# Turning gathered rows: VectorE blocks and a trip over DRAM instead of four TensorE transposes per tile

## The chip, the core and the metric

The kernel runs on one core of a Trainium2 chip. Its engines are TensorE (PE; its weight loads are shown as PEld), VectorE (DVE), ScalarE (ACT), GpSimd (POOL) and SyncE (SP). They run side by side, each through its own list of instructions in order, and they wait for each other on semaphores. DMA queues are started by SP, ACT and POOL; 16 DMA engines move the data. The metric is the device time of one execution in microseconds (us).

## What is computed

One block of cross-attention and one mixture-of-experts layer, over 64 sequences of 128 rows of width 512. Only the second half matters here. Cut to that:

```python
logits = xf @ router_w.T                       # xf: 8192 x 512, E = 8 experts
topk_vals, topk_idx = jax.lax.top_k(logits, 2)
topk_w = jax.nn.softmax(topk_vals, axis=-1)
...
gate, up = jnp.split(x_sorted @ w1[e].T, 2)    # 512 -> 2 x 352, per expert
y2 = (silu(gate) * up) @ w2[e].T               # 352 -> 512
y = (y2[inv] * exp_w[:, None]).reshape(T, 2, h).sum(axis=1)
```

Every product is made with operands that are split in a high and a low part, so that it takes three matmuls (high x high, high x low, low x high).

## The kernel before

The kernel has two attention passes (8 heads each), and then the expert stage, which takes the last quarter. In the attention passes all five engines work on units of one sequence and four heads. One habit of them matters here: q and k have to be turned (rows to columns), and this is done without TensorE. DVE transposes the 32x32 blocks of a 128x512 tile (L1000), SP stores the tile to DRAM (`send`, L552) and loads it back in four DMAs that put each block to its place (`fetch`, L560).

The expert stage runs over 135 tiles of 128 rows. A tile is a piece of one expert's list of (token, weight) pairs. The loop over tiles is written out eight tiles per round (META = 8). No scheduler is at work: each engine has a function `tile(t, it, n)` and goes through it in that order.

- **ACT** loads the list entries of a tile five tiles ahead (`entries`, L1244), applies Silu to the gate product (L1258), copies the transposed rows out of PSUM as the high part xgT_h (`rows_out`, L1249), and copies the transposed hidden values (L1263, L1264).
- **POOL** gathers the rows of a tile from DRAM with an indirect DMA (`gather`, L1210), three tiles ahead, and adds the results to the output with an indirect DMA that accumulates (`scatter`, L1220), two tiles behind. A scatter waits until the one before has landed (semaphore `added`).
- **PE** for tile t: turns the hidden values of tile t-1 (`hidden_in`, L1348, three transposes), makes the gate and up products of tile t into ps_g and ps_u (`first`, 12 matmuls each), turns the gathered rows of tile t+1 into ps_xt (`rows_in`, L1320, four transposes), and makes the output product of tile t-1 into ps_y (`second`, 9 matmuls).
- **DVE** multiplies gate and up (hid, L1290), makes the low part of the turned rows (`rows_rest`, xgT_l, L1274), scales the output rows by their weights (`weigh`, yw, L1281), and makes the low part of the turned hidden values (L1297).
- **SP** loads the experts' weights into three slots, one DMA after another, as slots come free (L1193).

xgT_h and xgT_l exist once, so rows_out of tile t+1 waits until the up products of tile t are done (`u_mm`), and the gate products of tile t+1 wait for rows_rest (`xt_lo`). The lines L1310, L1311 and L1312 are the three matmuls of the helper `three`, for whichever product.

Of the kernel before, what the change touches and what calls it, by code (L numbers as in the profile page):

```python
# [28 lines left out]
P = 128  # L29
# [31 lines left out]
def rounds(eng, body, n):  # L61

    body(0)
    body(1)
    with eng.Fori(2, n - 1) as i:
        body(i)
    body(n - 1)
# [26 lines left out]
def build(nc, x, ctxT, Wq, Wk, Wv, Wo, gq, gk, router_w, w1T, w2T, out):  # L94
# [26 lines left out]
    q_moved, k_moved = (nc.dram_tensor(f"{n}_moved", (2, P, 512), F32).ap() for n in "qk")  # L121
# [4 lines left out]
    with ExitStack() as keep:  # L126
# [46 lines left out]
        with ExitStack() as att:  # L173
# [209 lines left out]
            def attention_pass(ctx, pass_, route):  # L383
# [92 lines left out]
                c_hi, c_split, p_scaled = sems("c_hi c_split p_scaled")  # L476

                ew_here, ew_hi, ew_lo, ew_stored = sems("ew_here ew_hi ew_lo ew_stored")
# [32 lines left out]
                def _(sp):  # L511
# [14 lines left out]
                    def load_c(q):  # L526
                        wait(sp, c_split, q.b - 1)
# [42 lines left out]
                    def load_ew(it):  # L570
                        wait(sp, ew_lo, it)
                        sp.dma_start(ew_in[:, 0:EW], ew_piece(ew_src, it)).then_inc(ew_here, 16)

                    def store_ew(it):
                        sp.wait_ge(ew_hi, it + 1)
                        sp.wait_ge(ew_lo, it + 1)
                        for part, buf in zip(ew_dst, (ew_h, ew_l)):
                            sp.dma_start(ew_piece(part, it), buf[:, 0:EW].bitcast(F32)).then_inc(ew_stored, 16)
# [74 lines left out]
                def _(pe):  # L653
# [31 lines left out]
                    def unit(u, it, n):  # L685
# [3 lines left out]
                        if there(u):  # L689

                            wait(pe, c_split, here.b + 1)
# [396 lines left out]
                def _(pool):  # L1088
                    pool.wait_ge(setup_done, SETUP)

                    def split_c(q):
                        pool.wait_ge(c_here[q.s], (q.before + 1) * 16)
                        wait(pool, v_mm, q.b * 2 - 2)
                        nc.gpsimd.tensor_tensor(cT_h[:, q.s, :, :], c_in[:, q.s, :, :], one[:, :, :].broadcast_to([P, NCC, P]),
                                                ALU.mult).then_inc(c_hi, 1)
                        pool.wait_ge(c_hi, q.b + 1)
                        nc.gpsimd.tensor_tensor(cT_l[:, q.s, :, :], c_in[:, q.s, :, :],
                                                cT_h[:, q.s, :, :].bitcast(F32), ALU.subtract).then_inc(c_split, 1)
# [3 lines left out]
                    def unit(u, it, n):  # L1102
# [20 lines left out]
                        if n == 1 and there(u):  # L1123
                            pool.wait_ge(ew_here, (it + 1) * 16)
                            wait(pool, ew_stored, it * 32)
                            nc.gpsimd.tensor_tensor(ew_h[:, 0:EW], ew_in[:, 0:EW], one[:, 0, :].broadcast_to([P, EW]),
                                                    ALU.mult).then_inc(ew_hi, 1)
                        if n == 2 and there(u):
                            pool.wait_ge(ew_hi, it + 1)
                            nc.gpsimd.tensor_tensor(ew_l[:, 0:EW], ew_in[:, 0:EW], ew_h[:, 0:EW].bitcast(F32),  # L1130
                                                    ALU.subtract).then_inc(ew_lo, 1)
# [7 lines left out]
        with ExitStack() as ctx:  # L1139
# [11 lines left out]
            AHEAD = META - 3  # L1151
            meta = sb("meta", [P, META, 2], U32)
            ROWS_IN = 4
# [5 lines left out]
            yw = sb("yw", [P, ROWS_IN, DIM])  # L1159
            ps_g, ps_u, ps_xt, ps_ht, ps_y2 = (bank(n) for n in ("ps_g", "ps_u", "ps_xt", "ps_ht", "ps_y2"))  # L1160

            meta_here, xg_here = sems(" ".join(f"meta{i}" for i in range(META))), sems("xg0 xg1 xg2 xg3")
            added, = sems("added")
            xg_clear, = sems("xg_clear")
            xt_mm, g_mm, u_mm, ht_mm, y_mm = sems("xt_mm g_mm u_mm ht_mm y_mm")
# [33 lines left out]
            def _(pool):  # L1199
# [6 lines left out]
                def gather(t, it, k):  # L1206
                    n = k % META
                    pool.wait_ge(meta_here[n], (it + k // META + 1) * 16)
                    wait(pool, xt_mm, t - ROWS_IN + 1)
                    pool.indirect_dma_start(  # L1210
                        out=xg[:, n % ROWS_IN, :], out_offset=None, in_=xn2_rows[:, :],
                        in_offset=bass.IndirectOffsetOnAxis(ap=meta[:, n, 0:1], axis=0),
                        bounds_check=t + (T - 1), oob_is_err=False).then_inc(xg_here[n % ROWS_IN], 16)

                def scatter(t, k):
# [6 lines left out]
                        in_=yw[:, n % ROWS_IN, :], in_offset=None, bounds_check=t * 2 + (T - 1), oob_is_err=False,  # L1222
                        compute_op=ALU.add).then_inc(added, 16)

                for t in range(ROWS_IN - 1):
# [12 lines left out]
            def _(act):  # L1238
# [14 lines left out]
                rows_out(0)  # L1253

                def tile(t, it, n):
# [3 lines left out]
                    if there(t + 1):  # L1259
                        rows_out(t + 1)  # L1260
# [10 lines left out]
            def _(dve):  # L1271
                def rows_rest(t):
                    wait(dve, xt_hi, t + 1)
                    nc.vector.tensor_tensor(xgT_l[:, :], ps_xt[:, :], xgT_h[:, :].bitcast(F32), ALU.subtract  # L1274
                                            ).then_inc(xt_lo, 1)

                def weigh(t, n):

                    wait(dve, y_mm, t + 2)
                    wait(dve, added, (t - ROWS_IN + 1) * 16)  # L1280
                    nc.vector.tensor_scalar(yw[:, n % ROWS_IN, :], ps_y2[:, :], meta[:, n % META, 1:2].bitcast(F32), None,  # L1281
                                            ALU.mult).then_inc(yw_done, 1)

                rows_rest(0)

                def tile(t, it, n):
# [4 lines left out]
                    if there(t + 1):  # L1291
                        rows_rest(t + 1)
# [11 lines left out]
            def _(pe):  # L1304
# [9 lines left out]

                def rows_in(t, it, k):
                    n = k % META
                    pe.wait_ge(xg_here[n % ROWS_IN], (it * (META // ROWS_IN) + k // ROWS_IN + 1) * 16)
                    wait(pe, xt_lo, t)
                    for i in range(NXC):
                        mm = pe.transpose(ps_xt[:, i * P:(i + 1) * P], xg[:, n % ROWS_IN, i * P:(i + 1) * P], ident[:, :])  # L1320
                    mm.then_inc(xt_mm, 1)
# [29 lines left out]
                rows_in(0, 0, 0)  # L1351

                def tile(t, it, n):
# [8 lines left out]
                    if there(t + 1):  # L1362
                        rows_in(t + 1, it, n + 1)
# [34 lines left out]
```

## Time and profile before

| what | value |
|---|---|
| time, median of 3 runs | 3763.83 us (3759.4 to 3764.71) |
| profiled execution, its own time | 3765.74 us |
| its span, first to last instruction | 3764.0 us |
| PE busy | 3652.9 us, 97% |
| DVE busy | 2242.0 us, 60% |
| ACT busy | 2254.3 us, 60% |
| POOL busy | 1103.8 us, 29% |
| DMA, mean over the span | 166 GB/s |

Busy shares are averages over stages with different limits. The attention passes take the time to about 2820 us; the expert stage begins at about 2831 us, when ACT issues the first list entries, and its last output product ends near 3756 us. Matmuls are pipelined, so that the distance between the starts of two of them says more than the length that is shown for one.

### The profile page before, as it was taken

How to read it: one execution, taken by the hardware profiler on the slowest of the kernel's cores; microseconds unless marked ns; L12 is line 12 of the kernel's file. 1: busy time of each engine (PE TensorE's matmuls, PEld its weight loads, DVE VectorE, ACT ScalarE, POOL GpSimd, SP SyncE). 2: the span in 40 equal slices, each digit the busy share in tenths (PEclk: the TensorE clock that was granted, in tenths of full speed). 3: DMA queues.
4: the chain of work that ended last, by engine and by line, in shares of the span. 5: the costliest groups of instructions: out<-in, count | busy, mean ns of one | idle time of the engine just before them, and what ended most of it. 6: DMA issues, size and time to landing. Idle time of an engine off the chain costs nothing. (4 is left out here: it accounts for less than half of the span.)

```text
span 3764.0 us, 83734 instructions
## 1 busy us (share of the span) xinstructions
PE 3652.9 (97%) x20132; PEld 3169.3 (84%) x20133; DVE 2242.0 (60%) x7065; ACT 2254.3 (60%) x9436; POOL 1103.8 (29%) x1054
## 2 busy tenths in 40 slices
PE   7999999999999997999999999999978999999999
PEld 5888888888888875888888888888867999999998
DVE  5555555555555445888888888888883333333333
ACT  6777777777777766777777777777752222222222
POOL 2222222222222211233333333333323333333343
PEclk9999999999999998999999999999998999999999
DMA  6566665665666656555555555555555545555443
GB/s 212 190 192 194 188 192 190 192 195 186 192 190 193 194 172 196 169 184 182 177 184 180 185 174 180 179 186 178 179 178 146 130 84 114 122 119 114 85 73 54
DMA packets 600210, 623.15 MB, mean 166 GB/s; under 512 B 88399, under 2 KB 395599, under 8 KB 600016
## 3 DMA queue, kind: packets, MB, share of 16 engines
q1 hardware_dynamic: 546368, 554.95, 46.6%
q0 software_dynamic: 34336, 67.28, 9.8%
q10 hardware_dynamic: 19440, 0.15, 0.3%
q8 instruction: 29, 0.48, 0.1%
q14 instruction: 37, 0.30, 0.0%
HBM read 336.99 MB, written 288.76 MB: 166 GB/s over the span
## 5 line engine op out<-in xcount | busy, mean ns | idle before, releaser
L1111 POOL TENSOR_TENSOR p_sb<-p_sb,rden 128x512 f32<-128x512 f32 x256 | 267.0, 1043 | 1969.3 <-DVE rden L1050 1969.3
L833 ACT ACTIVATE p_sb<-ps_s,sbias,sscale 128x128 f32<-128x128 f32 x1024 | 455.6, 455 | 255.6 <-DVE sbias L1024 255.6
L659 PE MATMUL ps_q<-slots,xT_h 128*128 128x512 f32 x1024 | 411.7, 402 | 0.1
L659 PE MATMUL ps_y<-slots 128*128 128x512 f32 x1024 | 399.1, 390 | 9.5 <-DVE slots L1029 9.5
L660 PE MATMUL ps_q<-slots,xT_h 128*128 128x512 f32 x1024 | 399.8, 390 | 0.0
L661 PE MATMUL ps_q<-slots,xT_l 128*128 128x512 f32 x1024 | 399.5, 390 | 0.0
L661 PE MATMUL ps_y<-slots 128*128 128x512 f32 x1024 | 399.4, 390 | 0.0
L660 PE MATMUL ps_y<-slots 128*128 128x512 f32 x1024 | 398.4, 389 | 0.0
L861 ACT ACTIVATE pT<-ps_pt 128x512 f32<-128x512 f32 x256 | 153.2, 598 | 401.1 <-PE ps_pt L752 401.1
L1220 POOL DMA_INDIRECT out<-yw,meta x135 | 213.1, 1578 | 478.5 <-DVE yw L1281 445.1
L920 DVE SCALAR_TENSOR_TENSOR ln_room<-x_rows,w_raw 128x512 f32<-128x512 f32 x512 | 338.7, 689 | 2.3
L781 ACT ACTIVATE junk_act<-ps_k 128x128 f32<-128x128 f32 x1024 | 269.5, 278 | 51.7 <-PE ps_k L661 51.5
L710 PE MATMUL ps_s<-kT,qT 128*128 128x128 f32 x2048 | 272.9, 276 | 27.3 <-ACT qT L804 27.3
L842 ACT ACTIVATE k_sb<-ps_k,rs 128x128 f32<-128x128 f32 x1024 | 293.8, 384 | 6.1 <-DVE rs L886 6.1
L1290 DVE TENSOR_TENSOR hid<-ps_u,sg 128x352 f32<-128x352 f32 x135 | 70.8, 524 | 372.0 <-issue 330.5
L701 PEld LDWEIGHTS ps_o<-pT,v_sb 128*128 128x128 f32 x2048 | 267.2, 191 | 26.7 <-ACT pT L861 6.2
L781 ACT ACTIVATE junk_act<-ps_q 128x128 f32<-128x128 f32 x1024 | 281.1, 333 | 4.3 <-PE ps_q L661 4.3
L710 PEld LDWEIGHTS ps_s<-kT,qT 128*128 128x128 f32 x2048 | 250.8, 193 | 28.8 <-ACT qT L804 26.1
L701 PE MATMUL ps_o<-pT,v_sb 128*128 128x128 f32 x2048 | 270.2, 275 | 4.1 <-ACT pT L861 4.1
L1000 DVE STREAM_TRANSPOSE k_blocks<-k_sb 128x512 f32<-128x512 f32 x256 | 180.2, 704 | 138.1 <-ACT k_sb L842 137.8
L781 ACT ACTIVATION_READ_ACCUMULATOR junk_act<-ps_q 128x1 f32 x1024 | 260.3, 266 | 0.0
L1249 ACT ACTIVATE xgT_h<-ps_xt 128x512 fp32r<-128x512 f32 x135 | 80.9, 599 | 273.6 <-PE ps_xt L1320 273.6
(170 smaller groups left out, 9855.3 us busy)
## 6 DMA issues: line engine op xcount, KB each, us to landing
k_moved<-k_blocks SPq DMA_DIRECT2D x256, 256.0 KB, 3.0
q_moved<-q_blocks SPq DMA_DIRECT2D x256, 256.0 KB, 2.6
kT<-k_moved SPq DMA_DIRECT2D x1024, 64.0 KB, 2.0
q_parts<-q_moved SPq DMA_DIRECT2D x1024, 64.0 KB, 2.0
slots<-w_parts SPq DMA_DIRECT2D x64, 352.0 KB, 3.8
ln_room<-in_x SPq DMA_DIRECT2D x64, 256.0 KB, 2.8
c_in<-in_ctxT SPq DMA_DIRECT2D x128, 128.0 KB, 2.9
xT_parts<-xT_h SPq DMA_DIRECT2D x64, 256.0 KB, 2.1
```

The costliest lines, as they stand in the source:

```text
L659: pe.matmul(out_, a_h, b_h, start=start and i == 0, stop=False)
L660: pe.matmul(out_, a_h, b_l, start=False, stop=False)
L661: mm = pe.matmul(out_, a_l, b_h, start=False, stop=stop and i == len(terms) - 1)
L701: four(lambda c: pe.matmul(ps_o[:, c], v_sb[:, (n - 3) % VB, c], pT[:, c], start=True, stop=True)).then_inc(o_mm, 1)
L710: mm = pe.matmul(ps_s[:, h * P:(h + 1) * P].rearrange("p (i r) -> p i r", i=4), qT[:, h, :, :].rearrange("p i r -> p (i r)"), kT[:, m.s, : ...
L781: ins = nc.scalar.activation(junk_act[:, at + h, :], ps[:, h * P:(h + 1) * P], ACT.Square, accum_out=ss[:, at + h:at + h + 1])
L833: ins = nc.scalar.activation(p_sb[:, c], ps_s[:, c], ACT.Exp, bias=sbias[:, h:h + 1], scale=sscale[:, n % 2, h:h + 1], accum_out=den[:, h: ...
L842: ins = nc.scalar.activation(k_sb[:, c], ps_k[:, c], ACT.Copy, scale=rs[:, h:h + 1])
L920: ins = nc.vector.scalar_tensor_tensor(out=junk_dve[:, e % 4, :], in0=xn2[:, q.s, :], scalar=1.0, in1=rw_b[:, e, :], op0=ALU.mult, op1=ALU ...
L1000: return nc.vector.transpose(blocks, rows.rearrange("p (h j c) -> p h j c", h=4, j=4))
L1111: nc.gpsimd.tensor_tensor(heads4(p_sb[:, :]), heads4(p_sb[:, :]), over_heads(rden[:, :]), ALU.mult).then_inc(p_scaled, 1)
L1220: pool.indirect_dma_start(out=out[:, :], out_offset=bass.IndirectOffsetOnAxis(ap=meta[:, n, 0:1], axis=0), in_=yw[:, n % ROWS_IN, :], in_o ...
```

## The change

In the expert stage PE no longer turns the gathered rows; `rows_in` and ps_xt are gone. In their place:

- DVE transposes the 32x32 blocks of a gathered tile into x_blocks (`rows_turn`), three tiles ahead.
- ACT's queue stores x_blocks to a DRAM buffer x_moved (`send_x`, one DMA of 256 KB), and loads it back as x_parts with the blocks in their places (`fetch_x`, four DMAs of 64 KB), one tile later.
- ACT's copy to xgT_h and DVE's remainder xgT_l now read x_parts in SBUF instead of ps_xt in PSUM, and write with the two block axes exchanged.
- POOL gathers four tiles ahead instead of three, and issues the scatter of a tile step before its gather. A gather waits for DVE's turn (`x_turned`) instead of PE's transposes.

Besides, pairs of semaphores that count the two steps of one split are merged into one (`c_step` for c_hi and c_split, `ew_step` for ew_hi and ew_lo), and the loop helper takes the number of last rounds to write out (still one).

```diff
-            AHEAD = META - 3
+            AHEAD, GATHER, TURN = 5, 4, 3
...
+            x_blocks, x_parts = (sb(n, [P, 2, 4, 4, 32]) for n in ("x_blocks", "x_parts"))
-            ps_g, ps_u, ps_xt, ps_ht, ps_y2 = (bank(n) for n in ("ps_g", "ps_u", "ps_xt", "ps_ht", "ps_y2"))
+            ps_g, ps_u, ps_ht, ps_y2 = (bank(n) for n in ("ps_g", "ps_u", "ps_ht", "ps_y2"))
...
                 def tile(t, it, n):
-                    if there(t + ROWS_IN - 1):
-                        gather(t + ROWS_IN - 1, it, n + ROWS_IN - 1)
                     if there(t - 2):
                         scatter(t - 2, n - 2)
+                    if there(t + GATHER):
+                        gather(t + GATHER, it, n + GATHER)
...
-                def rows_out(t):
-                    wait(act, xt_mm, t + 1)
+                def rows_out(t, it, k):
+                    wait(act, x_here[k % 2], (it * (META // 2) + k // 2 + 1) * 64)
                     wait(act, u_mm, t)
-                    nc.scalar.activation(xgT_h[:, :], ps_xt[:, :], ACT.Copy).then_inc(xt_hi, 1)
+                    nc.scalar.activation(xgT_h.rearrange("p (c i r) -> p i c r", c=4, i=4), x_parts[:, k % 2, :, :, :],
+                                         ACT.Copy).then_inc(xt_hi, 1)
+
+                def send_x(t, k):
+                    wait(act, x_turned, t + 1)
+                    act.dma_start(x_moved[k % 2], x_blocks[:, k % 2, :, :, :].rearrange("p j c r -> p (j c r)")
+                                  ).then_inc(x_sent, 16)
+
+                def fetch_x(t, k):
+                    wait(act, x_sent, (t + 1) * 16)
+                    wait(act, xt_lo, t - 1)
+                    by_quadrant = x_moved[k % 2].rearrange("(i c) (j x) -> j c i x", i=4, j=4)
+                    for part in range(4):
+                        act.dma_start(x_parts[part * 32:part * 32 + 32, k % 2, :, :, :].rearrange("p i c r -> p i (c r)"),
+                                      by_quadrant[part]).then_inc(x_here[k % 2], 16)
...
-                rows_out(0)
+                send_x(0, 0)
+                fetch_x(0, 0)
+                send_x(1, 1)
+                fetch_x(1, 1)
+                rows_out(0, 0, 0)
+                send_x(2, 2)
...
                     if there(t + 1):
-                        rows_out(t + 1)
+                        rows_out(t + 1, it, n + 1)
+                    if there(t + TURN - 1):
+                        fetch_x(t + TURN - 1, n + TURN - 1)
+                    if there(t + TURN):
+                        send_x(t + TURN, n + TURN)
...
+                def rows_turn(t, it, k):
+                    dve.wait_ge(xg_here[k % ROWS_IN], (it * (META // ROWS_IN) + k // ROWS_IN + 1) * 16)
+                    wait(dve, x_sent, (t - 1) * 16)
+                    nc.vector.transpose(x_blocks[:, k % 2, :, :, :].rearrange("p j c r -> p c j r"),
+                                        xg[:, k % ROWS_IN, :].rearrange("p (c j d) -> p c j d", c=4, j=4)
+                                        ).then_inc(x_turned, 1)
...
                     if there(t + 1):
-                        rows_rest(t + 1)
+                        rows_rest(t + 1, n + 1)
+                    if there(t + TURN):
+                        rows_turn(t + TURN, it, n + TURN)
                     if there(t - 1):
                         weigh(t - 1, n - 1)
...
-                    if there(t + 1):
-                        rows_in(t + 1, it, n + 1)
                     if there(t - 1):
                         second(t - 1, s_before)
```

ACT, one tile in the first round of the expert stage, before (names in brackets are the semaphores that an instruction waits for):

```order
L1258 ACTIVATE sg<-ps_g 128x352 [waits hid_done_x,g_mm_x]
L1249 ACTIVATE xgT_h<-ps_xt 128x512 [waits u_mm_x,xt_mm_x]
L1263 ACTIVATE hidT_h<-ps_ht 128x256 [waits y_mm_x,ht_mm_x]
L1264 ACTIVATE hidT_h<-ps_ht 96x128
L1243 TENSOR_LOAD tile_plan
L1243 ISA x2
L1244 ISA
L1244 DMA meta<-lists 128x2
```

The same tile of ACT after the change:

```order
L1280 ACTIVATE sg<-ps_g 128x352 [waits hid_done_x,g_mm_x]
L1252 ACTIVATE xgT_h<-x_parts 128x4x4x32 [waits u_mm_x,xh0_x]
L1265 DMA x_parts<-x_moved 32x4x128 [waits xt_lo_x,x_sent_x]
L1265 DMA x_parts<-x_moved 32x4x128 x3
L1257 DMA x_moved<-x_blocks 128x512 [waits x_turned_x]
L1289 ACTIVATE hidT_h<-ps_ht 128x256 [waits y_mm_x,ht_mm_x]
L1290 ACTIVATE hidT_h<-ps_ht 96x128
L1246 TENSOR_LOAD tile_plan
L1246 ISA x2
L1247 ISA
L1247 DMA meta<-lists 128x2
```

Five DMA issues now stand between the copy to xgT_h and the copies to hidT_h, the first with a wait for an earlier send, the last with a wait for DVE's turn.

DVE, one tile after the change (before, the row of L1301 is missing and the remainder reads ps_xt):

```order
L1326 TENSOR_TENSOR hid<-ps_u,sg 128x352 [waits ht_mm_x,u_mm_x,silu_done_x]
L1308 TENSOR_TENSOR xgT_l<-x_parts,xgT_h 128x4x4x32 [waits xt_hi_x]
L1301 STREAM_TRANSPOSE x_blocks<-xg 128x4x4x32 [waits x_sent_x,xg0_x]
L1315 TENSOR_SCALAR yw<-ps_y,meta 128x512 [waits y_mm_x]
L1335 TENSOR_TENSOR hidT_l<-ps_ht,hidT_h 128x256 [waits ht_hi_x]
L1335 TENSOR_TENSOR hidT_l<-ps_ht,hidT_h 96x128
```

The turn of a tile three ahead stands between the remainder of the next tile and the scaling of the output rows of the tile before.

PE before, from the last up product of a tile to the first output product:

```order
L1312 MATMUL ps_u<-slots,xgT_l 128x352
L1320 MATMUL ps_xt<-ident,xg 128x128 [waits xt_lo_x,xg2_x]
L1320 MATMUL ps_xt<-ident,xg 128x128 x3
L1310 ISA [waits ht_lo_x]
L1310 MATMUL ps_y<-slots,hidT_h 128x512
```

And after, at the same place (the helper's lines are now L1348 to L1350):

```order
L1348 MATMUL ps_u<-slots,xgT_h 128x352
L1349 ISA
L1349 MATMUL ps_u<-slots,xgT_h 128x352
L1350 MATMUL ps_u<-slots,xgT_l 128x352
L1348 ISA [waits yw_done_x,ht_lo_x]
L1348 MATMUL ps_y<-slots,hidT_h 128x512
```

The four transposes and their wait for the gathered rows are gone; the output product follows the up product.

## Rows read from the trace of the kernel before

**Rows 1.** Stretches: length; busy PE, PEld, DVE, ACT, POOL; clock, DMA share, GB/s.
```profile
2850.00:3000.00 150.00, 150.00 (x893) 139.44 (x893) 57.04 (x111) 35.40 (x88) 56.62 (x44) 1.00 0.62 142
...
3500.00:3600.00 100.00, 100.00 (x595) 92.75 (x595) 38.76 (x75) 23.83 (x60) 38.55 (x30) 1.00 0.44 76
```

**Rows 2.** Chain that ended last: start, length, what; two neighbouring tiles.
```profile
3736.46 0.44 PE ps_xt L1320 x4
...
3743.20 0.44 PE ps_xt L1320 x4
```

**Rows 3.** Timeline of PE, last two tiles: start, length, engine, line, operation.
```profile
3742.87 0.33 PE L1312 MATMUL ps_u<-slots,xgT_l 128*128 x1
...
3743.71 0.39 PE L1311 MATMUL ps_y<-slots,hidT_h 128*128 x1
...
3749.60 0.32 PE L1312 MATMUL ps_u<-slots,xgT_l 128*128 x1
...
3749.99 0.39 PE L1311 MATMUL ps_y<-slots,hidT_h 128*128 x1
```

**Rows 4.** Timelines of PE, DVE and ACT along one tile; brackets: idle before, releaser.
```profile
3102.78 0.33 PE L1312 MATMUL ps_u<-slots,xgT_l 128*128 x1
...
3105.74 0.41 PE L1310 MATMUL ps_g<-slots,xgT_h 128*128 x1
...
3103.20 0.52 DVE L1290 TENSOR_TENSOR hid<-ps_u,sg 128x352 f32<-128x352 f32 x1 [2.72 <-issue]
3104.21 0.69 DVE L1274 TENSOR_TENSOR xgT_l<-ps_xt,xgT_h 128x512 fp32r<-128x512 f32 x1 [0.49 <-ACT xgT_h L1249]
3105.78 0.75 DVE L1281 TENSOR_SCALAR yw<-ps_y,meta 128x512 f32<-128x512 f32 x1 [0.88 <-PE ps_y L1312]
...
3103.58 0.60 ACT L1249 ACTIVATE xgT_h<-ps_xt 128x512 fp32r<-128x512 f32 x1 [1.90 <-PE ps_xt L1320]
3106.02 0.39 ACT L1263 ACTIVATE hidT_h<-ps_ht 128x256 fp32r<-128x256 f32 x1 [1.84 <-PE ps_ht L1348]
...
3107.95 0.47 ACT L1258 ACTIVATE sg<-ps_g 128x352 f32<-128x352 f32 x1 [1.39 <-PE ps_g L1312]
```

**Rows 5.** Attention's moves: SP timeline, line views (min/median/max ns), DMA from 100 to 2700 us.
```profile
1325.87 1.78 SPq L560 DMA_DIRECT2D kT<-k_moved  x4
...
L1000 DVE STREAM_TRANSPOSE k_blocks<-k_sb x256: 679/711/715, 21.7 to 2782.0; 128x512 f32<-128x512 f32 x128
...
L804 ACT ACTIVATE qT<-q_parts,gqk x256: 706/715/747, 44.6 to 2793.6; 128x512 f32<-128x512 f32 x128
...
q1 hardware_dynamic: 494988, 482.44, 58.6%
...
q_moved<-q_blocks SPq DMA_DIRECT2D x240, 256.0 KB, 2.6
...
DMA to landing us min/median/max: 1.8/2.0/8.9
```

**Rows 6.** Timeline of POOL, two scatters; the first one's landing; all scatters' landings.
```profile
3108.37 1.58 POOL L1220 DMA_INDIRECT out<-yw,meta  x1 [4.25 <-issue]
...
3114.36 1.58 POOL L1220 DMA_INDIRECT out<-yw,meta  x1 [3.05 <-DMA out<-yw,meta]
...
out<-yw,meta POOLq DMA_INDIRECT x1, 5.2
...
DMA to landing us min/median/max: 2.7/4.7/6.1
```

**Rows 7.** Timeline of PE, start of the expert stage.
```profile
2839.29 1.12 PE L1320 MATMUL ps_xt<-ident,xg 128*128 128x128 f32 x4 [9.74 <-DMA xg<-xn_rows,meta]
2842.02 0.65 PE L1310 MATMUL ps_g<-slots,xgT_h 128*128 x1 [1.61 <-DMA slots<-w_parts]
```

**Rows 8.** Timeline near the end of attention: a DVE product beside POOL's indirect DMA.
```profile
2816.93 1.38 POOL L1118 DMA_INDIRECT lists<-entry,pos_u  x1 [11.35 <-DVE token L974]
...
2816.79 0.68 DVE L920 SCALAR_TENSOR_TENSOR ln_room<-x_rows,w_raw 128x512 f32<-128x512 f32 x1
...
2817.40 0.69 DVE L920 SCALAR_TENSOR_TENSOR ln_room<-x_rows,w_raw 128x512 f32<-128x512 f32 x1
```

More of the change, by code:

```diff
@@ L58, in wait, with rounds @@
     eng.wait_ge(sem, value)
-def rounds(eng, body, n):
+def rounds(eng, body, n, last=1):
     body(0)
     body(1)
-    with eng.Fori(2, n - 1) as i:
+    with eng.Fori(2, n - last) as i:
         body(i)
-    body(n - 1)
+    for i in range(n - last, n):
+        body(i)
 class Seq:
@@ L120, in build @@
     xT_parts = nc.dram_tensor("xT_parts", (2, T, DIM), F32).ap()
-    q_moved, k_moved = (nc.dram_tensor(f"{n}_moved", (2, P, 512), F32).ap() for n in "qk")
+    q_moved, k_moved, x_moved = (nc.dram_tensor(f"{n}_moved", (2, P, 512), F32).ap() for n in "qkx")
     w1_parts = nc.dram_tensor("w1_parts", (2, E * DIM, I2), F32).ap()
@@ L474, in attention_pass @@
                     xn2_stored, entered = sems("xn2st0 xn2st1"), sems("ent0 ent1")
-                c_hi, c_split, p_scaled = sems("c_hi c_split p_scaled")
-                ew_here, ew_hi, ew_lo, ew_stored = sems("ew_here ew_hi ew_lo ew_stored")
+                c_step, p_scaled = sems("c_step p_scaled")
+                ew_here, ew_step, ew_stored = sems("ew_here ew_step ew_stored")
                 NORM, LN, ROUTE = 5, 4, 9
@@ L526, in load_c @@
                     def load_c(q):
-                        wait(sp, c_split, q.b - 1)
+                        wait(sp, c_step, (q.b - 1) * 2)
                         sp.dma_start(c_in[:, q.s, :, :],
@@ L570, in load_ew @@
                     def load_ew(it):
-                        wait(sp, ew_lo, it)
+                        wait(sp, ew_step, it * 2)
                         sp.dma_start(ew_in[:, 0:EW], ew_piece(ew_src, it)).then_inc(ew_here, 16)
                     def store_ew(it):
-                        sp.wait_ge(ew_hi, it + 1)
-                        sp.wait_ge(ew_lo, it + 1)
+                        sp.wait_ge(ew_step, (it + 1) * 2)
                         for part, buf in zip(ew_dst, (ew_h, ew_l)):
@@ L689, in unit @@
                         if there(u):
-                            wait(pe, c_split, here.b + 1)
+                            wait(pe, c_step, (here.b + 1) * 2)
                             weights(u, UP_TO_K)
@@ L1208, in gather @@
                     pool.wait_ge(meta_here[n], (it + k // META + 1) * 16)
-                    wait(pool, xt_mm, t - ROWS_IN + 1)
+                    wait(pool, x_turned, t - ROWS_IN + 1)
                     pool.indirect_dma_start(
@@ L1271, in _, with rows_rest @@
             def _(dve):
-                def rows_rest(t):
+                def rows_turn(t, it, k):
[4 more added lines that the diff above has]
+                                        ).then_inc(x_turned, 1)
+                def rows_rest(t, k):
                     wait(dve, xt_hi, t + 1)
-                    nc.vector.tensor_tensor(xgT_l[:, :], ps_xt[:, :], xgT_h[:, :].bitcast(F32), ALU.subtract
+                    by_tile = [a.rearrange("p (c i r) -> p i c r", c=4, i=4) for a in (xgT_l, xgT_h)]
+                    nc.vector.tensor_tensor(by_tile[0], x_parts[:, k % 2, :, :, :], by_tile[1].bitcast(F32), ALU.subtract
                                             ).then_inc(xt_lo, 1)
@@ L1279, in weigh @@
                     wait(dve, y_mm, t + 2)
-                    wait(dve, added, (t - ROWS_IN + 1) * 16)
-                    nc.vector.tensor_scalar(yw[:, n % ROWS_IN, :], ps_y2[:, :], meta[:, n % META, 1:2].bitcast(F32), None,
+                    wait(dve, added, (t - ROWS_OUT + 1) * 16)
+                    nc.vector.tensor_scalar(yw[:, n % ROWS_OUT, :], ps_y2[:, :], meta[:, n % META, 1:2].bitcast(F32), None,
                                             ALU.mult).then_inc(yw_done, 1)
-                rows_rest(0)
+                for t in range(TURN):
+                    rows_turn(t, 0, t)
+                rows_rest(0, 0)
                 def tile(t, it, n):
@@ L1313, in three @@
                     return mm
[L1315 to L1321, printed above, removed]
                 def slot(t):
@@ L1349, in hidden_in @@
                     mm.then_inc(ht_mm, 1)
-                rows_in(0, 0, 0)
                 def tile(t, it, n):
```

26 lines of the change are left out of this document (14 added, 12 removed).

## The prediction, made before the changed kernel was run

> **What bounds the kernel now.** I read the stretches first: where is TensorE the limit? In the expert stage (2850 to 3756 us) PE is busy for all of every window at a granted clock of 1.00, that is 2.4 GHz, while DVE, ACT and POOL are busy for 38, 24 and 38% of it [rows 1]. The chain of waits then says what the end is made of: PE instructions back to back, and among them, once per tile, the four transposes into ps_xt with 0.44 us [rows 2]. So time taken out of PE's row comes off the end, as long as nothing else needs more than PE's new period. The old period is the distance between two such pieces of the chain, 3743.20 - 3736.46 = 6.74 us [rows 2].
>
> **What the transposes are worth.** The last two tiles show PE with and without them. With them the second output product starts 3743.71 - 3742.87 = 0.84 us after the last up product has started; the last tile has none, and there it takes 3749.99 - 3749.60 = 0.39 us [rows 3]. Difference 0.45, the chain says 0.44; I take 0.445. The loop issues them for tiles 1 to 134: 134 x 0.445 = **59.6 us off**, and the new period is 6.74 - 0.445 = 6.29 us. Tile 0's own transposes stand ahead of the loop and come under the start, below.
>
> **What it adds, laid along one tile.** I put 0 at the end of the up products, 3102.78 + 0.33 = 3103.11. Before, DVE's hid starts at +0.09, ACT's copy of ps_xt at +0.47, DVE's remainder at +1.10 to +1.79, the next gate product at +2.63, and ACT's copy of hid's transposes at +2.91 [rows 4]. After, everything on PE past 0 comes 0.445 earlier: gate at +2.19, hid's transposes ready for ACT at +2.47, end of the next up products at +6.29.
> - **ACT's copy** now needs only the up products and old data, so it starts at +0.09. It reads SBUF and writes permuted; the row of that shape takes 0.715 us (attention's qT) [rows 5] and not 0.60 [rows 4]. Done at +0.81.
> - **DVE's remainder** keeps its shape: 0.69 us [rows 4], +0.85 to +1.54. PE wants it at +2.19: 0.6 us spare. This is the tightest cover, and if it were gone every microsecond past it would be PE's, 135 times.
> - **The fetch**: four DMA issues in SP's row take 1.78 us [rows 5]. On ACT they stand behind the copy: +0.81 to +2.59. The median landing of such moves is 2.0 us after issue [rows 5], the last at about +4.2; the next tile's copy asks for them at +6.38, so 2.2 us spare.
> - **DVE's turn**: 0.711 us, as in attention [rows 5], +1.6 to +2.3. Behind it stands the scaling of the output tile yw, which starts at +2.35 instead of +2.67 since PE is earlier too. The gather that the turn waits for is issued one tile further ahead than before, so that wait is met.
> - **The send** waits for the turn, and is issued at +2.6. It lands 2.6 us later [rows 5], at +5.2; the fetch that waits for it comes at +7.1: 1.9 us spare.
> - **What is queued behind the send on ACT**: the copies of hid's transposes, at about +3.0 instead of +2.91 [rows 4]. They are for output products that come only after the next gate and up products, at about +6.1. Then the list entries as now, and Silu, which PE makes ready at +4.40 (before +4.84) and which takes 0.47 us [rows 4]. From +4.9 to the next copy at +6.38 ACT has 1.5 us with nothing.
>
> So on PE's path the added work costs nothing. It is hidden by the 2.2 us of output products and turns that lie between the up products and the next gate product, and by the tiles of lead of the round trip.
>
> **POOL.** A scatter-add may start only when the one before has landed. In the pair where that wait shows, 3108.37 to 3114.36, the landing took 5.2 us and the start came 0.8 us after it [rows 6]; the median landing is 4.7 us [rows 6]. So the chain of scatters needs 4.7 + 0.8 = 5.5 us per tile: 1.2 spare before, 0.8 after. The swap of gather and scatter on POOL puts the gather into the time in which the scatter lands, and costs nothing.
>
> **DMA.** In attention the 16 engines were busy 58.6% of 2600 us for 482.44 MB [rows 5]: 50.5 us of one engine per MB. One tile's send and fetch are 0.524 MB, 26.5 us of one engine or 1.65 us of all 16, per 6.29 us: 26% more. Where expert weights stream in, the share goes from 0.62 to about 0.88, later from 0.44 to 0.70 [rows 1]. Busy, not full.
>
> The Trainium skill (DMA: Bandwidth & Descriptors, Issuing engines are not separate DMA queues) says that transfers started by any engine end up on the same 16 DMA engines and interleave; so ScalarE's queue does not keep this traffic away from the scatters. What that would do here is rival C. No run here shows it yet.
>
> **The start of the stage.** Before, the first gather's landing releases the transposes at 2839.29, and the first gate product starts at 2842.02 [rows 7]: 2.73 us. After, tile 0 goes turn 0.71, send 2.6, fetch 1.78, then on the same queue the send of tile 1, 2.6, its fetch 1.78, and only then the copy 0.72 and the remainder 0.69: 10.9 us, with some 0.8 us of handovers 11.7. So **+9 us**, once. The sends' landings have a minimum of 1.8 and a maximum of 8.9 us in that row [rows 5], which bounds it at +7.5 and about +21; gathers and weights are under way then, but few, and I stay near the median.
>
> **The merged semaphores** in the attention stages (c_step, ew_step) wait for the same events; nothing.
>
> **Sum.** -59.6 + 9 = -50.6 us. Against the profiled execution's 3765.74 us that is 3715; it lies 1.9 us above the median of 3763.83, and the same step from the median is 3713. I say **3714**.
>
> **Rivals.**
> A. PE stays the bound, as above: 3714, from 3711 (a start of +7.5 and the transposes at their 0.45), less the 0.2% of a measurement 3703, to 3726 (the start at its long end). Chance 0.71.
>
> B. The round trip comes late while weights stream in. Send and fetch have 2 us of cover, and the longest landing in attention was 8.9 us against 2.0 to 2.6 [rows 5]. If the half of the tiles at a share near 0.88 fell back to the old period, 67 x 0.445 = 30 us go: 3744. For it: a late send stops ACT's whole queue. Against: attention moves twice as many such blocks at 0.59. Chance 0.15.
>
> C. **Slower**: the scatter chain becomes the bound. It decides from a landing of 6.29 - 0.8 = 5.5 us, and the gain is gone, start included, at 5.87 (period 6.67). The new traffic holds the engines for 1.65 us per tile; if most of it falls into the scatters, the median 4.7 becomes the present maximum, 6.1 [rows 6], the period 6.9, and the stage 134 x (6.9 - 6.74) = 22 us longer, with the start 3797. For it: 0.8 us is little. Against: by the layout above the scatter is issued at about +3.9 and lands by +8.6, the send's data are through by +5.2, and the fetch's start at about +8. At a share of 0.62 the rows' median is where it is. Chance 0.09.
>
> D. The remainder on DVE is held up, because it now has two SBUF inputs (before, one of them lay in PSUM). POOL's indirect DMA instructions last up to 1.58 us [rows 6]; if one holds the remainder for 1.05 us, 0.6 us of cover go and 0.45 are lost, which is just what the transposes gave: 3714 + 59.6 = 3774; in four tiles of five 3762. Against: in the trace a DVE product with two SBUF inputs (L920) takes 0.69 us while an indirect DMA of POOL is under way [rows 8], no more than its neighbours. Chance 0.05, by half within 0.2%, by half slower.
>
> The Trainium skill (SBUF — State Buffer, Who interferes with whom) has the rule for D: an instruction of DVE with two SBUF inputs contends with one of GpSimd that reads SBUF, and one of them waits. By L920's row an indirect DMA does not count as such a one.
>
> That the change does not do what it says can be left aside: in its order of instructions PE has no ps_xt.
>
> **How the numbers follow.** Forecast A, 0.71. Range 3703 to 3752: all of A and the larger part of B, about 0.81; outside are C, most of D and B's worse end. A measurement of this kernel tells some 0.2% (7.5 us) from no change. Faster: A and nearly all of B, 0.85; same: half of D and B's end, 0.04; slower: C and half of D, 0.11.
>
> **What would show it.** In the changed profile PE should be 100% busy in the stage with a period of 6.29 us, the last up and the first output product 0.16 us apart in every tile, and the first gate product near 2851. ACT should have about 4.6 us of work and issues per tile, with no long wait for x_sent. For B, PE waits for xgT_l in the first 600 us of the stage and not later. For C, POOL's scatters wait mostly for the scatter before them, and DVE's yw for the scatters, with landings over 5.5 us. For D, the remainder is longer than 0.7 us where POOL is busy. The forecast is wrong if PE has gaps ahead of its gate products, or if the transposes' 0.44 us turns up in another product.

## The result and the profile after

The changed kernel takes 3741.62 us (3735.96 to 3746.34), the kernel before beside it 3763.96; the ratio is 0.9938, 95% interval 0.9926 to 0.995. So 22 us came off where 50 were forecast. The profiled execution took 3741.3 us, 24.4 less than that of before.

The stretches of [rows 1] in the changed kernel (length; busy PE, PEld, DVE, ACT, POOL; clock, DMA share, GB/s):

```profile
2850.00:3000.00 150.00, 142.38 (x785) 129.07 (x786) 67.42 (x129) 35.66 (x87) 53.10 (x41) 0.98 0.80 201
...
3500.00:3600.00 100.00, 100.00 (x575) 92.84 (x574) 50.77 (x96) 25.95 (x64) 44.79 (x32) 1.00 0.77 164
```

PE is full only in the second one. In the first, where expert weights stream in, it misses 7.6 of 150 us; before, it was full in both. The clock of 0.98 there belongs to the start and not to the loss: it was granted at 0.50 (1.2 GHz) from 2848 to 2854 us, after PE had stood for 23 us, at 0.86 to 2860, and at 1.00 (2.4 GHz) from then on. The chain near the end, against [rows 2]:

```profile
3714.97 0.33 PE ps_ht L1378 x3
...
3721.26 0.33 PE ps_ht L1378 x3
```

No ps_xt, and a period of 6.29 us. Now a tile in the quiet part, against [rows 4] (timelines of PE, ACT with its queue, DVE; brackets: idle before, releaser):

```profile
3605.58 0.32 PE L1350 MATMUL ps_u<-slots,xgT_l 128*128 x1
3605.74 0.39 PE L1348 MATMUL ps_y<-slots,hidT_h 128*128 x1
...
3608.09 0.41 PE L1348 MATMUL ps_g<-slots,xgT_h 128*128 x1
...
3601.73 0.38 ACTq L1257 DMA_DIRECT2D x_moved<-x_blocks  x1
...
3606.00 0.63 ACT L1252 ACTIVATE xgT_h<-x_parts 128x512 fp32r<-128x512 f32 x1 [1.52 <-PE ps_u L1350]
3606.14 1.78 ACTq L1265 DMA_DIRECT2D x_parts<-x_moved  x4
3608.02 0.38 ACTq L1257 DMA_DIRECT2D x_moved<-x_blocks  x1
3608.50 0.39 ACT L1289 ACTIVATE hidT_h<-ps_ht 128x256 fp32r<-128x256 f32 x1 [1.87 <-PE ps_ht L1378]
...
3606.66 0.69 DVE L1308 TENSOR_TENSOR xgT_l<-x_parts,xgT_h 128x512 fp32r<-128x512 f32 x1
3607.27 0.70 DVE L1301 STREAM_TRANSPOSE x_blocks<-xg 128x512 f32<-128x512 f32 x1
```

Up and output products stand 0.16 us apart, and the gate product comes 2.19 us after the up products' end at 3605.90, as laid out. ACT's queue issues the fetch at 3606.14, while the copy still runs (3606.00 to 3606.63); the prediction had put it behind the copy. One number to keep: a send is issued at 3601.73, and ACT wants it landed at 3606.14, when its fetch is due. **A send may take 4.41 us.**

A late tile, from the same three timelines and PE's:

```profile
2891.62 2.25 ACTq L1265 DMA_DIRECT2D x_parts<-x_moved  x4
...
2899.85 0.63 ACT L1252 ACTIVATE xgT_h<-x_parts 128x512 fp32r<-128x512 f32 x1 [3.72 <-DMA x_parts<-x_moved]
...
2900.51 0.69 DVE L1308 TENSOR_TENSOR xgT_l<-x_parts,xgT_h 128x512 fp32r<-128x512 f32 x1 [3.82 <-ACT xgT_h L1252]
...
2901.41 0.42 PE L1348 MATMUL ps_g<-slots,xgT_h 128*128 x1 [2.37 <-issue]
```

The fetch was issued by 2893.87, the copy could start only at 2899.85, remainder and gate product follow it, and PE stands for 2.37 us. The waits while weights stream and after, from 2855 to 3735 us (waiter, line, releaser: total us, times, longest):

```profile
POOL xg L1213 <- DMA meta<-lists: 189.9, 79, 26.0
...
ACT xgT_h L1252 <- DMA x_parts<-x_moved: 72.8, 47, 3.7
...
ACT hidT_h L1289 <- DVE x_blocks L1301: 59.0, 23, 4.6
```

From DVE's timeline I took the distances between the starts of hid. All tiles from about the 98th on have 6.29 us. The first 98 lose 25.6 us over that, in single tiles of up to 9.45. On PE the loss has two forms: 13.5 us between hid's transposes and the next gate product (**late remainder**: fetched blocks late), and 12.0 us between output products and hid's transposes (**late hid**: Silu late, since ACT's queue is held ahead of it by a fetch that waits for its send, or a send that waits for its turn). The first hid starts at 2856.66, 8.8 us later than before. Together: -134 x 0.445 + 25.6 + 8.8 = -25.2 us; measured were -24.4.

### The profile page after: what moved, and what is told of

It is laid out like the page before. It is cut to its first block and busy times, and to the rows that moved or that the text cites. A ratio compares the mean times of both kernels' runs of the same rounds, so it can differ in the third digit from the quotient of the medians.

```text
span 3739.5 us, 83773 instructions
## 1 busy us (share of the span) xinstructions
PE 3604.8 (96%) x19592; PEld 3112.2 (83%) x19593; DVE 2322.1 (62%) x7200; ACT 2258.4 (60%) x9436; POOL 1117.6 (30%) x1054
## 5 line engine op out<-in xcount | busy, mean ns | idle before, releaser
L710 PE MATMUL ps_s<-kT,qT 128*128 128x128 f32 x2048 | 272.7, 276 | 24.6 <-ACT qT L804 24.4
L1223 POOL DMA_INDIRECT out<-yw,meta x135 | 214.6, 1590 | 260.3 <-DMA out<-yw,meta 124.9
L1289 ACT ACTIVATE hidT_h<-ps_ht 128x256 fp32r<-128x256 f32 x135 | 52.0, 385 | 315.8 <-PE ps_ht L1378 178.8
```

The source lines that it names most:

```text
L710: mm = pe.matmul(ps_s[:, h * P:(h + 1) * P].rearrange("p (i r) -> p i r", i=4), qT[:, h, :, :].rearrange("p i r -> p (i r)"), kT[:, m.s, : ...
```

## The experiments

Theory at the outset: the round trip lands late while weights stream (rival B of the prediction). Rivals: the list entries are late; the scatters are the bound; the loss has nothing to do with the weights; the transposes were worth less than 60 us. "Excess" is the sum of the hid distances over the undisturbed one, of the profiled execution alone; times are medians of all executions.

### Is it the weights, is it the trip, what are the transposes worth

**Weights hardly stream** (e1).

```diff
-                        sp.dma_start(to, source).then_inc(w_here, 16)
+                        sp.dma_start(to[0:1, :], source[0:1, :]).then_inc(w_here, 16)
```

> Left out: of every expert weight load in the expert loop only one row of 128 is fetched, so the weights hardly stream (135 tiles, round trip and scatters unchanged). In the changed kernel every tile past about 3500 us, where the weights have ended, takes 6.29 us between two hids, and the 98 tiles before that together lose 26 us over that. Theory: the lateness comes from the weights' traffic, so that without it all tiles take 6.29 and the time is 3741.6 - 26 = about 3715 us. Rival 1, the first hundred tiles are slow for another reason (loop code, the distance between list entries, gather and turn): the tile periods keep their excess, 3735 to 3745. Rival 2, TensorE's clock (0.98 in those windows instead of 1.00) is the cause and not its result: the gaps on TensorE stay, time above 3735.

Measured: 3714.38 us, 0.9863 of before (0.9846 to 0.9879); excess none; PE is full, at a clock of 1.00, in this stretch and in the three of 200 us that follow it:

```profile
2860.00:3060.00 200.00, 200.00 (x1148) 185.66 (x1146) 101.30 (x191) 52.55 (x128) 88.17 (x65) 1.00 0.76 165
```

The whole loss hangs on the weights' traffic.

**Without the trip** (e2).

```diff
-                    wait(act, x_here[k % 2], (it * (META // 2) + k // 2 + 1) * 64)
+                    wait(act, x_turned, t + 1)
-    x_parts[:, k % 2, :, :, :], ACT.Copy)
+    x_blocks[:, k % 2, :, :, :], ACT.Copy)
-    (send_x and fetch_x, all calls)
```

(Shortened: DVE's remainder reads x_blocks too, and its turn waits for the remainder of two tiles before instead of for a send.)

> Left out: the move of the turned blocks over DRAM. ScalarE's copy and VectorE's remainder read the turned blocks directly; turn, gathers, list entries, scatters and weight streaming stay. Theory (send and fetch land too late): the wait on them is gone, also ScalarE's queue held by the send; tiles 6.29, 26 us come back, and of the start's 9 us some 7: 3741.6 - 26 - 7 = about 3708. Rival 1 (list entries late behind ScalarE's queue, and so gather and turn): the turn is late as before, 15 to 20 of the 26 us stay: 3725 to 3735. Rival 2 (the chain of scatters is the bound while weights stream): as rival 1, less what 20% less DMA traffic gives back: 3715 to 3735, with waits on yw in TensorE's or VectorE's row.

Measured: 3704.5 us, 0.9841 (0.9825 to 0.9858), no excess, first hid at 2842.92 instead of 2856.66:

```profile
2860.00:3060.00 200.00, 200.00 (x1146) 185.43 (x1145) 103.28 (x192) 52.07 (x127) 83.83 (x64) 1.00 0.64 132
```

With the weights still streaming, the loss is gone too. So it takes both, trip and weights. Late list entries are no cause that stands apart from the trip, since here they stayed 5 tiles ahead; nor are the scatters, nor their new place ahead of the gathers on POOL, which is kept here.

**Four transposes put back on PE** (e3), of a constant, into a spare bank, with the trip kept.

```diff
+                    if there(t + 1):
+                        for i in range(NXC):
+                            pe.transpose(ps_xt[:, i * P:(i + 1) * P], ident[:, :], ident[:, :])
```

> Added: four transposes per tile of a constant square into an unused bank at the place where they stood before, waiting for nothing, with the round trip kept. Theory (a latency that is fixed and some tenths of a us too long for a 6.29 us period): at 6.74 us per tile most of the lateness is covered again. Of the excess of each tile over 6.74 us in the changed kernel some 11 us remain at most: 3741.6 + 59.6 - 26 + (0 to 11) = 3775 to 3786. Rival (each late tile costs a fixed amount whatever TensorE does, as a clock or code-fetch loss would): 3741.6 + 59.6 = about 3801. Theory that transposes cost nothing on TensorE, so that their removal brought less than 60: below 3765.

Measured: 3777.35 us, 1.0025 (1.0015 to 1.0036); period 6.72, excess 4.8 us. The transposes cost what the prediction said (6.72 - 6.29 = 0.43 per tile), and at the longer period most of the lateness is covered: a fixed loss in each late tile would have left the 25.6 us as they were. It also shows the trip by itself to be a loss: with the transposes still paid for, the kernel is slower than before.

### Which landing is late

Each transfer (list entries to gather, send to fetch, fetch to copy) has one tile to land. I gave them a second tile, alone and together. (Gather to turn has one tile too, and kept it in every run.)

**Entries 7 ahead, loop of 16 tiles** (e4).

```diff
-            META = 8
-            AHEAD, GATHER, TURN = 5, 4, 3
+            META = 16
+            AHEAD, GATHER, TURN = 7, 4, 3
```

> List entries are asked for 7 tiles ahead instead of 5 (16 slots instead of 8, loop body of 16 tiles); gather, turn, send and fetch as in the changed kernel. Theory (send and fetch land late): GpSimd's waits for list entries (190 us in the changed kernel) nearly vanish but the time stays, 3735 to 3742. Rival (late list entries make the gather and so the turn late): 15 to 26 us come back, 3715 to 3727.

Measured: 3762.08 us, 0.9988 (0.9979 to 0.9998), against both theories. The waits for entries are gone, but four single tiles take 11.98, 15.03, 13.64 and 13.86 us, each where the loop of 16 jumps back: 29.5 us over the period. The other tiles kept an excess of 25.7, as in the changed kernel. At the first of them PE and then ACT stand without a releaser:

```profile
3172.99 0.80 PE L1378 MATMUL ps_ht<-ident,hid 128*128 128x128 f32 x3 [3.69 <-issue]
...
3178.79 0.47 ACT L1280 ACTIVATE sg<-ps_g 128x352 f32<-128x352 f32 x1 [4.41 <-issue]
```

and from 3150 to 3350 us the queue of instructions moves data which the 8-tile loop does not need there:

```profile
q8 instruction: 17, 0.28, 0.6%
```

The Trainium skill (Runtime: NRT & Kernel Launch, Instruction fetch mechanics) says that a branch to a place outside the small instruction window has to fetch it by DMA first; these rows fit that for a body of 16 tiles, and the runs with 8 and 10 show no such tiles. That the engines stood for the fetch of instructions is argued from this, not shown. The edit measured two things, so I repeated it with 10 tiles, which also needs five buffers of rows instead of four. All runs with 16 or 10 tiles write out the last two rounds instead of one.

**Entries 7 ahead, loop of 10 tiles** (e4b; as above with META = 10, ROWS_IN, ROWS_OUT = 5, 5).

> List entries asked for 7 tiles ahead instead of 5, now with a loop body of 10 tiles (10 slots; with a body of 16 tiles four jumps back cost 5.7 to 8.8 us each, 29 in all, which hid the answer). Theory (send and fetch land late): the list waits on GpSimd vanish, the time stays at that of the changed kernel within 5 us, as long as a jump back costs nothing at 10 tiles. Rival (late entries, so late gathers and turns): 10 to 20 us faster than the changed kernel. If the body of 10 tiles is too long as well: single periods of over 10 us at every tenth tile, and a time above the changed kernel's.

**The loop of 10 alone** (e10; META = 10, AHEAD, GATHER, TURN = 5, 4, 3).

> The changed kernel with nothing but the loop body of 10 tiles (and 5 buffers of rows instead of 4) that the leads needed; list entries 5 ahead, gather 4, turn 3 as in the changed kernel. If the lists' lead was what the run with entries 7 ahead gained: excess as in the changed kernel, 20 to 28 us, time within 4 us of it less the 2.7 us of the shorter period (6.27 instead of 6.29). If the loop body or the fifth buffer had brought that gain: excess of 10 to 15 us, time 8 to 13 below the changed kernel.

**Send led by one tile more** (e5b): AHEAD, GATHER, TURN = 6, 5, 4, fetches still 2 ahead, x_moved and x_parts with five slots.

> Gather, turn and send one tile earlier, fetch where it was: the send has two tiles to land in instead of one (list entries 6 ahead, gather 5, turn and send 4; body of 10 tiles). In the changed kernel TensorE loses 13.5 us where a gate product waits for the remainder (fetch late) and 12.0 us where hid's transposes wait for a late hid (ScalarE's queue held ahead of Silu). Theory S (the send's landing is what is late; it holds ScalarE at the fetch's wait, and so Silu and the fetch): most of the 26 us come back, 3718 to 3728. Theory F (the fetch's own landing is late): the 13.5 us stay, 3728 to 3740.

**Fetch led by one tile more** (e6b): the same, but

```diff
-                    if there(t + TURN - 1):
-                        fetch_x(t + TURN - 1, n + TURN - 1)
+                    if there(t + FETCH):
+                        fetch_x(t + FETCH, n + FETCH)
```

with FETCH = 3.

> As the kernel before this one, but the spare tile is given to the fetch: issued one tile earlier, its blocks wait one tile in a buffer of their own; the send has one tile as in the changed kernel. Theory S (the send's landing): the fetch's lateness is covered (13.5 us come back), ScalarE's queue is still held at the fetch's wait for the send, so the 12.0 us of late hids stay: 3725 to 3735. Theory F (the fetch's own landing): 13 us or more come back, the wait for the fetched blocks vanishes, and the time is below that of the run with the earlier send.

**Entries and send** (e7c): AHEAD, GATHER, TURN, FETCH = 7, 5, 4, 2.

> Both leads together: list entries 7 ahead, gather 5, turn and send 4, fetch 2 (two tiles between entries and gather, two between send and fetch), and at the start the second send ahead of the first fetch. If late sends and late list entries are the two causes, each behind about half of the 26 us: excess 0 to 6 us, waits for list entries and for fetched blocks almost gone, first hid at about 2853 (3 to 4 us earlier than with the send's lead alone), time 3708 to 3715. If one cause stands behind both (traffic as such): no better than the better of the two alone, 3720 or more.

**All three** (e12): 8, 6, 5, 3. **Send and fetch** (e7b): 7, 6, 5, 3. **Entries and fetch** (e13): 7, 5, 4, 3.

> All three leads at once: list entries 8 ahead, gather 6, turn and send 5, fetch 3 (two tiles each for entries, send and fetch); body of 10 tiles; the second send ahead of the first fetch at the start. With entries and send led, TensorE lost 15.7 us where gate products wait for the remainder (fetched blocks late) and only 1.3 us to late hids. Theory (three landings, each too long for a lead of one tile while weights stream): both losses fall below 4 us together, the waits for fetched blocks vanish, 3708 to 3718. Rival (traffic as such; leads only move the loss to the transfer that comes last): 10 us or more stay as gaps somewhere, 3722 to 3732. A risk of its own: entries 8 ahead wait for the landing of the scatter two tiles back, in ScalarE's queue; if that holds ScalarE, late hids of over 10 us come back.

> As the kernel before this one, but list entries only 7 ahead, one tile before their gather as in the changed kernel (send and fetch have two tiles each). If late entries count by themselves, through late gathers and turns that hold ScalarE's queue at the send: late hids of 5 to 12 us as in the run with the send's lead alone (7.2 us), waits of ScalarE for turned blocks near 100 us, 3715 to 3728. If send and fetch were all: below 3715, equal to the kernel with all three.

> Entries two tiles before their gather and fetch two tiles before its copy, but the send only one tile before its fetch (entries 7 ahead, gather 5, turn and send 4, fetch 3). If the send's landing counts by itself, holding ScalarE at the fetch's wait: late hids of 4 to 10 us stay, late remainders below 5, 3716 to 3728. If entries and fetch were all: below 3715.

Measured; the last two columns are the two forms of loss on PE:

| second tile for | median us | of before (95%) | excess | late remainder | late hid |
|---|---|---|---|---|---|
| none (changed kernel) | 3741.62 | 0.9938 (0.9926-0.995) | 25.6 | 13.5 | 12.0 |
| none, again | 3736.58 | 0.9929 (0.9913-0.9946) | 23.9 | 11.0 | 11.2 |
| none, third time | 3738.94 | 0.9938 (0.9917-0.9958) | 18.7 | 10.4 | 8.8 |
| none, loop of 10 | 3741.61 | 0.9941 (0.9924-0.9958) | 26.9 | 13.4 | 12.4 |
| entries | 3730.73 | 0.9922 (0.9905-0.9938) | 13.8 | 9.0 | 4.4 |
| send | 3724.39 | 0.9897 (0.9881-0.9914) | 13.2 | 5.4 | 7.2 |
| fetch | 3745.15 | 0.9952 (0.9936-0.9969) | 25.9 | 4.6 | 18.3 |
| entries, send | 3728.74 | 0.9904 (0.9888-0.9921) | 16.5 | 15.7 | 1.3 |
| send, fetch | 3722.83 | 0.9881 (0.9865-0.9898) | 16.4 | 3.9 | 10.8 |
| entries, fetch | 3729.56 | 0.9907 (0.989-0.9923) | 11.6 | 3.7 | 7.4 |
| all three | 3713.68 | 0.9865 (0.9849-0.9882) | 0.8 | 1.9 | 0.0 |

The kernels with no lead differ by up to 8 us in excess, so the order of the middle rows is not settled. The excess is also that of one execution: for the entries the fastest of four (3723.67 us), for send and fetch the slowest (3730.71, where the fastest took 3713.96). The loop of 10 alone changes nothing that can be seen (26.9). Three things hold in all rows. The late remainder falls below 5 us in all four kernels with the fetch's lead and in no other. The late hid falls below 2 us only where entries and send both have theirs. And only with all three is the loss gone. So all three landings are too long, and each covers for another: taking one lead away from the three brings 11 to 16 us of excess back, and a fetch lead alone gains nothing, since ACT, held less by one wait, is held by the next. The times bear this out for the fetch's lead (0.9904 without it, 0.9865 with all three) and the send's (0.9907). For the entries' lead they are less clear: 0.9881 without it has an interval that overlaps that of all three, but beside the fetch's lead alone it takes 0.9952 to 0.9907.

The waits show by which one ACT is held: with the send and fetch led and the entries not (e7b), and with entries and send led and the fetch not (e7c):

```profile
ACT hidT_h L1291 <- DVE x_blocks L1304: 127.3, 37, 5.1
POOL xg L1212 <- DMA meta<-lists: 109.4, 52, 20.4
```

```profile
ACT xgT_h L1251 <- DMA x_parts<-x_moved: 68.0, 28, 3.7
```

In e7b, entries late, so gathers late, so turns late, and ACT stands at the send. In e7c ACT stands at the copy. With all three neither wait for entries nor for fetched blocks is left among the twenty largest, and PE is full again:

```profile
3000.00:3200.00 200.00, 200.00 (x1150) 185.47 (x1149) 102.63 (x192) 52.63 (x128) 84.00 (x64) 1.00 0.84 198
```

That is at a DMA share of 0.84, and from 3200 to 3400 us it loses 0.4 us at 0.87, where the changed kernel misses 4.9 at 0.84. So the mean share is no guide to the loss: the traffic was never too much, only too slow to land within one tile.

My expectations went wrong several times here. For e4b, the theory of the trip alone said no effect; its excess fell by 10 us against the changed kernel beside it (its time by 6, with overlapping intervals). e6b came out 10 us above all that either theory gave. In e7c entries and send were to be the two causes, with 0 to 6 us of excess left; 16.5 were left, and 15.7 of them were late remainders, which led to the run with all three. Its new order of the start was to bring the first hid to 2853, and it came at 2857.97; in the runs without it it lies anywhere from 2852 to 2862. e13 stands 1.6 us above its range, and the third timing of the changed kernel had 18.7 us of excess where 22 to 28 were expected.

**Weights in pieces of 64 rows** (e8).

```diff
-                        yield w_sb[0:n, slot, i, at // P, :].bitcast(F32), parts[i, bass.ds(e * rows + at, n), :]
+                        for a in range(0, n, 64):
+                            m = min(64, n - a)
+                            yield w_sb[a:a + m, slot, i, at // P, :].bitcast(F32), parts[i, bass.ds(e * rows + at + a, m), :]
```

> The expert weights are loaded in pieces of at most 64 rows instead of 128, still one at a time; all else as in the changed kernel. If a send is late because it stands behind one large weight load on the DMA engines: each waits less, the excess falls to 10 to 18 us, 3720 to 3731. If it is the mean traffic: the same bytes over a longer time, excess 22 to 30 us, 3733 to 3742.

Measured: 3748.44 us, 0.9957 (0.9944 to 0.997), above both ranges; excess 36.3. Two tiles, of 18.35 and 19.27 us, hold 25.0 of it; they are waits of PE for the weights themselves, which one at a time now take too long:

```profile
PE ps_g L1350 <- DMA slots<-w_parts: 20.0, 2, 10.4
```

The other tiles have 36.3 - 25.0 = 11.3, less than half of the changed kernel's 25.6. That speaks for the large single load as what a send stands behind, but the weights also stream longer and thinner here, so it is not settled by this run.

## Why the prediction was wrong, step by step

- **PE bounds, and the transposes are worth 0.445 us per tile**: right wherever nothing lands late. 6.29 us in every quiet tile, and e3 gives 0.43.
- **Copy, remainder, turn**: right within 0.1 us each; the copy takes 0.63 us instead of 0.715. The fetch starts 0.24 us after the up products' end and not 0.81, and the send 2.12 after it and not 2.6, since the queue does not wait for the copy; that shifts both nearly alike. Rival D has no row: the remainder takes 0.69, at most 0.75.
- **"It lands 2.6 us later ... 1.9 us spare"** (the send): this is the step that failed, by its size. The moment when the fetch wants it was right, 4.41 us after the issue. The landing, 2.6 us, came from attention's median. The changed kernel's own trace has no landing times for the sends; the run with the loop of 10 alone, which loses as much, has them (median us at the end): while weights stream, and from 3500 to 3700 us,

```profile
x_moved<-x_blocks ACTq DMA_DIRECT2D x96, 256.0 KB, 4.3
```

```profile
x_moved<-x_blocks ACTq DMA_DIRECT2D x32, 256.0 KB, 3.9
```

The shortest, median and longest landing while weights stream in that run, and over the same stretch in e1, where nothing is lost:

```profile
DMA to landing us min/median/max: 2.5/4.3/6.3
```

```profile
DMA to landing us min/median/max: 2.2/4.0/4.6
```

So even in the quiet part 0.5 us was spare and not 1.9, and while weights stream 41 of the 96 sends land past 4.41 us; in e1 2 of 100 do. The trace of before held a warning: the row of 1.8/2.0/8.9 [rows 5] mixes sends and fetches, and of k's 241 sends in it, from 100 to 2700 us, 58 landed past 4.41 us.
- **The fetch, "2.0 us after issue ... 2.2 us spare"**: mis-sized in the same way; 47 copies waited for it, 72.8 us in all.
- **"The gather ... is issued one tile further ahead than before, so that wait is met"**: failed. I looked at the gather's lead and not at what the gather itself waits for. List entries stand on ACT's queue, now among sends and fetches, and their median landing while weights stream went from

```profile
meta<-lists ACTq DMA_DIRECT2D x94, 1.0 KB, 1.7
```

before to

```profile
meta<-lists ACTq DMA_DIRECT2D x95, 1.0 KB, 3.6
```

after. In e2, without the trip, the median is 1.8, and nothing is lost.
- **Rival B** named the mechanism, its place (the stage's first 600 us) and nearly its price, 30 us against 25.6. The closeness of the price is in part luck: the 30 stood for half the tiles at the old period, and two more timings of the same kernel lost 23.9 and 18.7. What was wrong was to give it 0.15. Its "against", that attention moves twice as many such blocks, compared a mean share, which says nothing of how long a send takes to land.
- **Rival C**: scatters land later, 5.2 us median while weights stream and 7.5 at most, and POOL waited 124.9 us in all for the scatter before. But in the three-lead kernel, with the same transfers, that wait is 125.6 us, and nothing is lost. The landing from which the chain decides, 5.5 us, was passed in 35 of 94 tiles of the changed kernel while weights stream, but never in the median.
- **The share**, forecast 0.88 and 0.70: 0.80 and 0.77.
- **The start**, +9: the first hid is 8.8 us later, by errors that cancel. The first send landed about 4.6 us after issue and not 2.6, and the gather ahead of it came in sooner (DVE's first turn starts at 2836.57, where the transposes of before started at 2839.29). It is luck besides: in the two more timings of the same kernel the first hid came at 2854.71 and 2861.19, 6.9 and 13.4 us later than before:

```profile
2837.31 0.35 ACTq L1257 DMA_DIRECT2D x_moved<-x_blocks  x1
...
2841.90 1.90 ACTq L1265 DMA_DIRECT2D x_parts<-x_moved  x4
```

- **The Trainium skill's sentence on shared DMA engines** (DMA: Bandwidth & Descriptors, Issuing engines are not separate DMA queues) says that transfers started by different engines run on the same 16 DMA engines and interleave. The traces agree: ScalarE's sends land in a median of 4.3 us while SyncE's weights stream and in 4.0 where they hardly do. The prediction used it for the scatters alone; the transfers that this change adds were the ones to apply it to.

## What to carry to other kernels

When a step leaves an engine for a round trip over DMA, compare its lead with the longest landing that the trace shows beside the same neighbours, not with a median from another stage; here landings with one tile of lead, the send's with a median of 4.3 us against 4.4 allowed, lost 26 of the 60 us gained. The longest landing is the safe bound and not an exact one: in e1 sends of up to 4.6 us lost nothing. Then follow the chain backwards: other transfers beside the new ones get slower too (here 1 KB of list entries on the same queue, from 1.7 to 3.6 us; whether by the queue or by the DMA engines was not separated), and their leads have to grow as well. The three-lead kernel does that, takes 3713.68 us (0.9865 of before) against 3741.62 (0.9938), and is the version to keep.

## What the runs showed of the hardware that was not expected

A loop body of 16 tiles cost 5.7 to 8.8 us at each of four jumps back, with 0.28 MB of instructions moved between 3150 and 3350 us; bodies of 8 and 10 tiles showed none of this. At the first of the four, part of the cost is the clock: after PE had stood for 3.69 us it was granted at 0.52 from 3173.0 to 3176.5 us, and the gate products started some 0.29 us apart instead of 0.16. The same 256 KB move to DRAM landed in 2.6 us (median) in attention [rows 5] and in 3.9 to 4.3 here. With a body of 10 tiles the undisturbed period is 6.27 us instead of 6.29 (about 3 us over the stage); why was not looked into.
